# Attention over feature fields with a dense branch: the transposes of the probabilities moved ahead of the residual product in TensorE's order

**Profiler page.** One profiled execution on the slowest core, in us unless ns is written; L12 is line 12 of the kernel. 1 busy time (PEld: TensorE's weight loads), 2 busy tenths in 40 slices (PEclk: granted clock), 3 DMA queues, 4 the chain that ended last, 5 costly groups with the idle time before them and its releaser, 6 DMA issues.

```text
span 1996.2 us, 105327 instructions
## 1 busy us (share of the span) xinstructions
PE 1895.3 (95%) x44960; PEld 1682.9 (84%) x44960; DVE 1692.3 (85%) x3771; ACT 1373.8 (69%) x3993; POOL 897.1 (45%) x949
## 2 busy tenths in 40 slices
PE   1599999999999999999999999999999999999998
PEld 0488888888888888888888888888888888888887
DVE  3578889888898988889888898988889898888987
ACT  1466777767777777777767677677777777777775
POOL 6654454545445454454545445454444545444000
PEclk9999999999999999999999999999999999999998
DMA  4211111111111111111111111111111111111000
GB/s 112 66 30 30 31 29 33 28 32 31 30 33 28 31 30 30 31 28 34 27 33 29 31 32 29 32 29 30 31 30 33 27 33 29 31 31 26 19 20 17
DMA packets 67862, 64.73 MB, mean 32 GB/s; under 512 B 24056, under 2 KB 54792, under 8 KB 67400
## 3 DMA queue, kind: packets, MB, share of 16 engines
q1 hardware_dynamic: 47432, 37.52, 6.5%
q0 software_dynamic: 19968, 20.49, 5.4%
HBM read 27.24 MB, written 0.01 MB: 14 GB/s over the span
## 4 chain that ended last, share of the span: by engine, by line
PE 83%; DVE 4%; issue 2%; ACT 2%; POOL 0%; DMA 0%; ACTq 0%; POOLq 0%
PE SV L481 19%; PE Ob L498 13%; PE X L467 12%; PE X L460 8%; PE X L462 5%; PE X L461 5%; PE Mb L435 3%; PE Mb L436 3%; PE Mb L437 3%; PE Ob L460 3%; PE Ob L462 2%; PE Ob L461 2%; PE Ob L426 1%; PE Mb L453 1%; DVE pn L750 1%
## 5 line engine op out<-in xcount | busy, mean ns | idle before, releaser
L356 POOL DMA_INDIRECT emb<-L_rec_emb_table,idx_t x624 | 654.4, 1049 | 706.1 <-PE Ob L498 502.9
L745 DVE TENSOR_REDUCE den<-sd 103x16 f32<-103x624 f32 x384 | 308.2, 803 | 203.3 <-ACT sd L618 190.6
L481 PE MATMUL SV<-yv,xs 64*39 64x142 f32 x12288 | 453.5, 285 | 1.8 <-ACT v_sb L621 1.1
L481 PEld LDWEIGHTS SV<-yv,xs 64*39 64x39 f32 x12288 | 343.8, 112 | 41.4 <-issue 2.4
L725 DVE TENSOR_REDUCE mx<-SV 103x8 f32<-103x312 f32 x768 | 333.1, 474 | 23.1 <-PE SV L481 20.7
L498 PEld LDWEIGHTS Ob<-pt,v_sb 39*32 39x32 f32 x12288 | 272.4, 106 | 92.3 <-issue 92.1
L602 ACT ACTIVATE xs<-Ob 128x312 f32<-128x312 f32 x256 | 110.6, 432 | 346.1 <-PE Ob L498 346.1
L467 PE MATMUL X<-ident,pn 103*103 103x103 f32 x3072 | 342.0, 254 | 2.1 <-ACT yv L612 2.1
L333 POOL COPY xs<-embT 64x256 f32<-64x256 f32 x300 | 235.5, 785 | 216.4 <-PE Ob L498 93.5
L730 DVE TENSOR_TENSOR sd<-SV,mx 103x312 f32<-103x312 f32 x768 | 331.1, 473 | 0.1
L498 PE MATMUL Ob<-pt,v_sb 39*32 39x39 f32 x12288 | 323.5, 198 | 5.7 <-issue 5.4
(11 more groups left out here) (81 smaller groups left out, 2746.6 us busy)
## 6 DMA issues: line engine op xcount, KB each, us to landing
v_x<-v_sb SPq DMA_DIRECT2D x768, 39.0 KB
emb<-L_rec_emb_table,idx_t POOLq DMA_INDIRECT x624
xs<-L_rec_W SPq DMA_DIRECT2D x19, 256.0 KB
w<-L_rec_W SPq DMA_DIRECT2D x1, 512.0 KB
idx_in<-r_X SPq DMA_DIRECT2D x1, 312.0 KB, 3.9
b_b<-L_rec_b SPq DMA_DIRECT2D x1, 256.0 KB
b_b<-L_rec_b SPq DMA_DIRECT2D x1, 128.0 KB
w_b<-L_rec_W SPq DMA_DIRECT2D x1, 128.0 KB
```

The costliest lines, as they stand in the source:

```text
L356: nc.gpsimd.indirect_dma_start(out=emb[:, n % ER, f % 2 * D:(f % 2 + 1) * D], out_offset=None, in_=table, in_offset=bass.IndirectOffsetOnA ...
L481: last = nc.tensor.matmul(SV[64 * b:64 * b + F, at:at + YR], x_pair(u, e, p), yv[64 * e:64 * e + D, l, p, :], start=True, stop=True, skip_ ...
L745: nc.vector.tensor_reduce(den[:], pe_sb[:], AX.X, ALU.add).then_inc(den_ready, 1)
```

**Old kernel.**

| | before |
|---|---|
| time, median of 3 runs | 1996.71 us (1996.42 to 1998.89) |
| the profiled execution, its own time | 1997.95 us |
| its span | 1996.2 us |
| PE busy | 1895.3 us (95%) |
| PEld busy | 1682.9 us (84%) |
| DVE busy | 1692.3 us (85%) |
| ACT busy | 1373.8 us (69%) |
| POOL busy | 897.1 us (45%) |
| granted TensorE clock, mean | 0.997 |
| chain that ended last, share on PE | 83% |

**Computes.**

```python
def _mhsa(x, Wq, Wk, Wv, Wr):          # x: 2048 x 39 x 64, 2 heads of 32
    q, k, v = x @ Wq, x @ Wk, x @ Wv   # split into heads
    scores = einsum('bihd,bjhd->bhij', q, k)
    attn = softmax(scores)
    out = einsum('bhij,bjhd->bihd', attn, v)
    return relu(out + x @ Wr)          # x @ Wr is the residual
att = embed_x
for i in range(3):
    att = _mhsa(att, WQ[i], WK[i], WV[i], WR[i])
att_output = relu(att.reshape(B, 2496) @ Wlin)
h = relu(embed_x.reshape(B, 2496) @ W1 + b1)     # 2496 -> 512
h = relu(h @ W2 + b2)                            # 512 -> 256
dnn_output = relu(h @ W3 + b3)
return sigmoid(att_output + dnn_output)
```

**Change tried.** The eight transposes of the probabilities, with the wait for the probabilities and the waits for ACT's copies of the query-key product, are issued right behind the dense piece, ahead of the residual's wait, the residual product and the embedding chunk. They stood behind those. Nothing else is changed.

```diff
                     dense(t, ts)
+                if 0 <= u < TOTAL:
+                    pe.wait_ge(pn_ready, u + 1)
+                    for j in range(2):
+                        pe.wait_ge(y_ready, min(2 * s + j + 1, 2 * TOTAL))
+                        transposes(u, j)
                 if 0 < u <= TOTAL:
                     if layer_of(u - 1) == L - 1:
                         pe.wait_ge(lin_mult, last_outputs(u - 1))
...
                     product(Ob[:, 0:C], layer_of(u), 256, u % XS)
                 if chunk_at(s):
                     embedding(*chunk_at(s), u < 0)
-                if 0 <= u < TOTAL:
-                    pe.wait_ge(pn_ready, u + 1)
-                    for j in range(2):
-                        pe.wait_ge(y_ready, min(2 * s + j + 1, 2 * TOTAL))
-                        transposes(u, j)
                 if s < TOTAL:
```

**Outcome.** Change in run time: +0.26%.

The kernel after takes 2001.18 us (median of 16 runs, 1996.52 to 2007.55), the kernel before on the same occasions 1996.13 us (16 runs). The ratio is 1.0026, 95% interval 1.0015 to 1.0037: 5.2 us slower, with an interval from 3.0 to 7.4 us. The prediction had 2014 us.

The account below looks back on a forecast made before the run. The prediction took TensorE, busy for 95% of the span, to set the time. Its terms summed as 1996.7 + 34 - 4 - 13 + 2 = 2016 us, lowered to 2014 for VectorE's chain, with a range from 1992 to 2032.

Parts of the forecast that it names:

- The handover: Residual product behind the fp32 transposes: about 0.10 us more a step, 320 steps x 0.106 = +34 us.
- The wait for the copies: Transposes meet ACT's query-key product copies earlier: margin 0.1 us, seldom a wait; 2 us allowed for short dense pieces.
- The filled wait: Residual's wait for the last layer's multiplied outputs, 13.2 us in 20 waits: the transposes fill it, -13 us.
- the cheaper second-layer steps: Three steps of each tile with second-layer matmuls: the residual pays 0.08 us less, 48 x 0.08 = -4 us.
- The strongest other side: First product behind the transposes costs nothing extra: near 1980 us; chance of faster by over 0.2% 0.17.
- VectorE's chain: VectorE's chain may give back a little more, so 2014 us was said instead of the sum's 2016.

**Why the prediction was wrong.**

The direction was right (slower), the size was not: +17 us was forecast and +5.2 us (3.0 to 7.4) measured. The main cause of the measured outcome is that the transposes, in their new place, could start before ACT has finished the first copy of the query-key product in the middle steps of every tile, so that TensorE waits. Those waits are some 13 to 15 us. Without them the move would have been a gain, by an estimate from the other two terms (7.5 us lost and 13.5 us won) of some 6 us. The run that shows it let ACT make its copies ahead of its cast of `x_hi` in steps 5 to 16: in the changed kernel that shortened TensorE's stretch from the dense piece to the chunk by 10.8 us in these steps, and in the kernel with the move in all steps but 19 to 22 it took 7.6 us off the time. In the changed kernel itself the time fell by only 0.11%, within its uncertainty; the same order of the copies in the kernel before, where no transpose waits, cost 7 us, a part of which stays unexplained. With this order in both kernels, the move is a gain of 0.22% rather than a loss of 0.26%. The two other terms are a gain of 13.5 us in steps 19 to 23, most of it the filled wait, and a handover from the transposes to the residual of 7.5 us in steps 0 to 18.

Term by term:

**The handover, forecast at +34 us for 320 steps x 0.106 us, is the step that failed.** The prediction read what a residual behind fp32 matmuls costs from one interval, first product to second product: 0.25 us against 0.14. That interval does grow (0.228 us in the kernel after). But the record of the first product now starts only 0.031 us behind the last transpose, where a transpose otherwise takes 0.091 us. Over both intervals it is 0.259 us against 0.235 us, so the seam costs 0.024 us. Added up over steps 0 to 18 it is 7.5 us in the trace of the kernel after. The run that put only the embedding chunk ahead of the residual confirmed it: by the forecast's price it should have taken some 30 us more, and it took 0 to 5.6 us more. The entry of the scores did not change either: their first matmul starts 0.093 us later than one more matmul of the kind ahead of it would, behind the transposes before (0.184 us against 0.091) as behind the chunk after (0.201 against 0.108).

**The wait for the copies, forecast at +2 us in steps with a short dense piece only, was also mis-sized.** The prediction compared the end of the second copy with the start of the fifth transpose and found 0.1 us of margin. The copy that binds is the first, and what waits for it is not the first transpose but its weight load, one matmul (0.23 us) earlier. In most of the middle steps the first copy ends 0.13 to 0.15 us after the start of the last dense matmul. In the kernel before, the load started with the chunk, 0.66 us after that matmul's start, 0.52 us behind the copy's end. In the new place it could start with the last dense matmul itself, but the copy is not done, and a load that waited starts 0.11 us after the copy: it comes 0.24 to 0.26 us late. Most of that is hidden, because the load is ahead of its matmul; what is left is 0.05 to 0.12 us a step (median) in most of the middle steps, and 165 of 380 steps show it in the distance between the first two transposes. Over steps 0 to 18 it is 15.5 us when the lengthened intervals are added up, and 13 us as what the handover leaves of the 20.5 us by which TensorE's stretch grew in these steps. The Trainium skill, in "TensorE: Matmul & The Clock Gate" (section "Architectural detail: the array is 16× 32×32, not 1× 128×128"), says that TensorE's queue can pull weight loads ahead of matmuls in flight. The trace agrees: the load of the last dense matmul starts at 1007.18 us, 0.23 us ahead of that matmul.

**The filled wait, forecast at -13 us, and the cheaper second-layer steps, forecast at -4 us,** were together near 13 us. The wait of the residual for the last layer's multiplied outputs fell from 13.2 us to 0.8 us. TensorE's stretch in step 19 shrank by 10.9 us over the 16 tiles, and in steps 20 to 22 by 2.3 us. With the move in these four steps alone the kernel took 0.36% less (7 us), with it in all the other steps 0.73% more (15 us). With the move in those four alone step 23, where the residual still stands ahead, grew by 2 us, so a part of the wait came back there.

**The strongest other side,** that the first product costs nothing extra and the kernel ends near 1980 us, was nearly right about the handover, and missed the outcome mainly for the same waits on the copies that the forecast had at 2 us. The forecast's further -2 us, for VectorE's chain, had no measured term behind it.

The errors partly hid each other: the handover was about 26 us too high, the waits 11 to 13 us too low, and the gain about 4 us too high. That the sign came out right is partly luck: with the handover as it is and the waits at the forecast 2 us, the same sum would have been a gain of 7 to 8 us.

**What to carry to other kernels.**

Price a seam between two kinds of matmuls over both its sides, from the last start of the one to the second start of the other: a later end that is paid for by an earlier start is no cost. When an instruction that waits is moved forward on TensorE, count its slack at its first weight load, which runs one matmul ahead, and against each semaphore that it waits for in turn, not the last alone. And ask of a reordering in which of the periodic steps it pays: here four of 24 steps bring the gain, and moved in those alone the kernel is 0.36% faster (0.21 to 0.50).

**What the runs showed of the hardware that was not expected.**

Among full 128 x 128 matmuls and the 103 x 103 transposes, a weight load is recorded together with the start of the matmul before its own (0.002 to 0.003 us after it in the median), whether both are on the same kind of tiles or not. Where an `F32R` product stands behind fp32 transposes, it is the product's own matmul that is recorded early, 0.03 us behind its load, here in the kernel after.

```profile
1008.39 0.19 PEld L460 LDWEIGHTS Ob<-x_lo,w_hi 128*128 128x128 f32 x1
```

It then takes longer, 0.228 us to the next start instead of 0.144, so that the seam costs only 0.024 us behind the eight transposes and 0.003 us behind a single one.

A load that waited for a copy starts 0.11 us after that copy's recorded end, in both the kernel after and the one with early copies, and the profile names such a gap "issue" rather than the copy. So an "issue" wait of PEld that appears 192 times where it had been 2 times can be a dependency. It need not be: PEld's "issue" waits ahead of the scores rose from 5 to 384 in the same trace (2.4 to 78.8 us), and letting ACT copy earlier in steps 5 to 16 left them at 383. What told the dependency here was the constant 0.11 us to the end of one copy, and that the waits went where the copy came earlier.
